# The setup of a two-layer graph network's first layer, computed between VectorE's steps of the node stage

## The edit

VectorE's serial pieces become functions of a step number, called at the end of its node steps: the biases in steps 0 to 3, the sender scales in 4 to 6, the checks of the edges' order and the gather indices in every second step from 8 to 48, the run lengths in 51, 54 and 57, and the choice masks in every second step from 60 to 90. The column of sender scales is written by VectorE, 7 steps late, and no longer by GpSimd. GpSimd reads the flag before it waits for the table's writes. ScalarE's node step is the same except for one root in step 6: in a step it still takes the root for the next group, evicts, and then waits for the column of the group 6 steps back before it issues that group's write.

```diff
-            def send_column(g):
-                if g >= 4:
-                    pool.wait_ge(S[f"t0_out{g % 4}"], 16 * (g // 4))
-                G.tensor_copy(ya[:, g % 4, :, D], c_send[:, g * T:g * T + T]).then_inc(S["n_col"], 1)
...
-                if g == 0:
-                    pool.wait_ge(S["tables_rdy"], 1)
-                if g >= 3:
-                    send_column(g - 3)
-            for g in range(GROUPS - 3, GROUPS):
-                send_column(g)
-
-            for k in range(4):
-                pool.wait_ge(S[f"t0_out{k}"], 16 * LAPS[k])
             pool.wait_ge(S["idx_rdy"], 1)
             bad_n = flag_of(pool)
             with pool.If(bad_n > 0):
                 general_gathers(pool, 0)
+            for k in range(4):
+                pool.wait_ge(S[f"t0_out{k}"], 16 * LAPS[k])
...
+            def sender_scale(step):
+                if step == 0:
+                    dve.wait_ge(S["hist_done"], GROUPS)
+                    link(V.tensor_copy(count_clamp[:, :], bank[3][:, 0:HIGH + 1]))
...
+                elif step == 2:
+                    dve.wait_ge(S["deg_sqrt"], 1)
+                    V.reciprocal(c_send[:, :], dsq[:, 0, :]).then_inc(S["tables_rdy"], 1)
...
+            def order_checks(step):
+                dve.wait_ge(S["setup"], chain[0])
+                if step == 0:
+                    dve.wait_ge(S["order_in"], 16 * 6)
+                    checked(V.tensor_tensor(badrow[:, 0, :], cur_i[:, :], next_i[:, :], ALU.is_gt))
+                elif step == 1:
+                    checked(V.reduce_max(bad[:, 0:1], badrow[:, 0, :], AX))
...
@@ at the end of VectorE's node_step
+                at = i * U + u
+                if at < 4:
+                    biases(at)
+                elif at < 7:
+                    sender_scale(at - 4)
+                c = grp(i, u, 7)
+                if c:
+                    m, mslot, mr = c
+                    need(dve, S[f"t0_out{mslot}"], 16 * mr)
+                    if m == 0:
+                        dve.wait_ge(S["tables_rdy"], 1)
+                    V.tensor_copy(ya[:, mslot, :, D], c_send[:, m * T:m * T + T]).then_inc(S["n_col"], 1)
+                if 8 <= at < 50 and at % 2 == 0:
+                    order_checks((at - 8) // 2)
+                if 50 <= at < 59 and at % 3 == 0:
+                    run_lengths((at - 51) // 3)
+                if 60 <= at < 92 and at % 2 == 0:
+                    choices((at - 60) // 2)
+
+            rounds(dve, node_step, 7)
+
             ring_places(link)
...
@@ TensorE's node_step
+                    if g == 0:
+                        pe.wait_ge(S["bias_rdy"], 1)
                     affine(bank[6 + slot % 2], 0, [(hT[:, slot % 2, :], wn[:, :])], S["n_mm"])
+                if i * U + u == 42:
+                    pe.wait_ge(S["bad_psum"], 1)
+                    mm(bank[1][:, 0:1], ones[:, :], bad[:, 4:5], start=True, stop=True).then_inc(S["bad_psum"], 1)
...
@@ ScalarE
-            act.wait_ge(S["deg_sum"], 1)
-            A(dsq[:, 0, :], deg[:, 0, :], ACT.Sqrt).then_inc(S["deg_sqrt"], 1)
-
             def node_step(i, u):
+                if i * U + u == 6:
+                    act.wait_ge(S["deg_sum"], 1)
+                    A(dsq[:, 0, :], deg[:, 0, :], ACT.Sqrt).then_inc(S["deg_sqrt"], 1)
```

More of the change, by code:

```diff
@@ L729, in _ @@
                 ins.then_inc(S["hot_rdy"], 1)
[L731 to L757, removed]
+            def checked(ins):
+                chain[0] += 1
+                ins.then_inc(S["setup"], 1)
+            def biases(step):
+                if step == 0:
+                    dve.wait_ge(S["consts_in"], 16 * 15)
+                    V.tensor_tensor(bsum[:, 0, :], brow[:, 0, :], brow[:, 2, :], ALU.add)
+                    link(V.tensor_tensor(bsum[:, 1, :], brow[:, 1, :], brow[:, 2, :], ALU.subtract))
+                    checked(V.tensor_copy(bpart[:, 0, :, :], bsum[:, :, :]))
+                elif step == 1:
+                    dve.wait_ge(S["setup"], chain[0])
+                    link(V.tensor_tensor(bres[:, :, :], bsum[:, :, :], bpart[:, 0, :, :], ALU.subtract))
+                    link(V.tensor_copy(bpart[:, 1, :, :], bres[:, :, :]))
+                    checked(V.tensor_tensor(bres[:, :, :], bres[:, :, :], bpart[:, 1, :, :], ALU.subtract))
+                elif step == 2:
+                    dve.wait_ge(S["setup"], chain[0])
+                    link(V.tensor_copy(bpart[:, 2, :, :], bres[:, :, :]))
+                    link(V.tensor_scalar(bsel[:, :, :], bpart[:, 0, :, :], ident[0:3, 0:1], None, ALU.mult))
+                    checked(V.scalar_tensor_tensor(bsel[:, :, :], bpart[:, 1, :, :], ident[0:3, 1:2],
+                                                   bsel[:, :, :], ALU.mult, ALU.add))
+                elif step == 3:
+                    dve.wait_ge(S["setup"], chain[0])
+                    link(V.scalar_tensor_tensor(bsel[:, :, :], bpart[:, 2, :, :], ident[0:3, 2:3],
+                                                bsel[:, :, :], ALU.mult, ALU.add))
+                    for j in range(T):
+                        ins = V.tensor_copy(bias4[:, :, j, :], bsel[:, :, :])
+                    ins.then_inc(S["bias_rdy"], 1)
@@ new lines, in sender_scale @@
+            def sender_scale(step):
+                if step == 0:
+                    dve.wait_ge(S["hist_done"], GROUPS)
+                    link(V.tensor_copy(count_clamp[:, :], bank[3][:, 0:HIGH + 1]))
+                    checked(V.scalar_tensor_tensor(count_steps[:, :], bank[1][:, 0:HIGH + 1], 0.5,
+                                                   count_clamp[:, :], ALU.mult, ALU.add))
+                elif step == 1:
+                    dve.wait_ge(S["setup"], chain[0])
+                    link(V.tensor_tensor(count_clamp[:, 0:HIGH], count_steps[:, 1:], count_steps[:, 0:HIGH],
+                                         ALU.subtract))
+                    V.scalar_tensor_tensor(deg[:, 0, :], count_clamp[:, 0:HIGH], 1.0, bank[2][:, 0:HIGH],
+                                           ALU.add, ALU.add).then_inc(S["deg_sum"], 1)
+                elif step == 2:
+                    dve.wait_ge(S["deg_sqrt"], 1)
+                    V.reciprocal(c_send[:, :], dsq[:, 0, :]).then_inc(S["tables_rdy"], 1)
@@ new lines, in order_checks @@
+            def order_checks(step):
+                dve.wait_ge(S["setup"], chain[0])
+                if step == 0:
+                    dve.wait_ge(S["order_in"], 16 * 6)
+                    checked(V.tensor_tensor(badrow[:, 0, :], cur_i[:, :], next_i[:, :], ALU.is_gt))
+                elif step == 1:
+                    checked(V.reduce_max(bad[:, 0:1], badrow[:, 0, :], AX))
+                elif step == 2:
+                    dve.wait_ge(S["a_psum"], 1)
+                    checked(V.tensor_scalar(a_f[:, :], bank[0][:, 0:TILES + 1], -1.0, 0.0, ALU.add, ALU.max))
+                elif step == 3:
+                    checked(V.tensor_tensor(badrow[:, 0, :], a_f[:, 1:TILES + 1], a_f[:, 0:TILES], ALU.subtract))
+                elif step == 4:
+                    checked(V.reduce_max(wide_f[:, :], badrow[0:1, 0, :].rearrange("p (g j) -> p g j", j=T), AX))
+                elif step == 5:
+                    checked(V.tensor_scalar(wide[:, :], wide_f[:, :], SPAN - 2.0, None, ALU.is_gt))
+                elif step == 6:
+                    checked(V.tensor_scalar(badrow[:, 1, :], badrow[:, 0, :], SPAN - 1.0, None, ALU.is_gt))
+                elif step == 7:
+                    checked(V.reduce_max(bad[:, 1:2], badrow[:, 1, :], AX))
+                elif step == 8:
+                    checked(V.tensor_tensor(badrow[:, 0, :], a_f[:, 0:TILES], group_tile[:, :], ALU.subtract))
+                elif step == 9:
+                    checked(V.tensor_scalar(badrow[:, 1, :], badrow[:, 0, :], -float(BACK), None, ALU.is_lt))
+                elif step == 10:
+                    checked(V.reduce_max(bad[:, 2:3], badrow[:, 1, :], AX))
+                elif step == 11:
+                    checked(V.tensor_scalar(badrow[:, 1, :], badrow[:, 0, :], float(AHEAD), None, ALU.is_gt))
+                elif step == 12:
+                    checked(V.reduce_max(bad[:, 3:4], badrow[:, 1, :], AX))
+                elif step == 13:
+                    V.reduce_sum(bad[:, 4:5], bad[:, 0:4], AX).then_inc(S["bad_psum"], 1)
+                elif step == 14:
+                    checked(V.tensor_scalar(part_i[:, :], src_i[:, :], P - 1, 2, ALU.bitwise_and,
+                                            ALU.logical_shift_left))
+                elif step == 15:
+                    checked(V.tensor_scalar(row_i[:, :], src_i[:, :], 7, T - 1, ALU.logical_shift_right,
+                                            ALU.bitwise_and))
+                elif step == 16:
+                    checked(V.tensor_tensor(part_i[:, :], part_i[:, :], row_i[:, :], ALU.bitwise_or))
+                elif step == 17:
+                    checked(V.tensor_single_scalar(row_i[:, :], src_i[:, :], ((1 << 16) - 1) & ~(T * P - 1),
```

(57 more changed lines are left out.)

## What the kernel has to compute

```python
h = jnp.maximum(_layernorm(x), 0.0)
transf = h @ W_node + b_node
edg = edges @ W_edge + b_edge
sender_degree = jax.ops.segment_sum(ones, senders, num_segments=n) + 1.0
receiver_degree = jax.ops.segment_sum(ones, receivers, num_segments=n) + 1.0
norm = rsqrt(sender_degree)[senders] * rsqrt(receiver_degree)[receivers]
msgs = norm[:, None] * relu(transf[senders] + edg)
agg = segment_sum(msgs, receivers) + relu(transf + root_emb) / receiver_degree[:, None]
x = x + relu(agg)
```

## Baseline

| what | value |
|---|---|
| time, median of 3 runs (lowest, highest) | 1366.17 us (1365.7, 1370.87) |
| the profiled execution: its time, its span | 1368.84 us, 1367.0 us |
| VectorE between its last one-hot and its first node step | 101.70 to 111.83 us |
| first `h` group on GpSimd | 114.43 us |
| `h` groups begin, late in the node stage | 291.57 and 293.44 us |
| VectorE's setup of layer 0 after its node steps | 295.25 to 331.07 us |
| TensorE begins layer 0 | 334.81 us |
| busy share of the span: PE, DVE, ACT, POOL | 88%, 84%, 72%, 74% |

### Its profile

The page is one execution under the profiler, slowest core; times in us unless marked ns, Lnnn a source line. Parts: engine busy times, 40 slices in busy tenths (PEclk is TensorE's granted clock), DMA queues, the critical chain, the costliest instruction groups (busy, mean ns, idle before and its releaser), DMA issues.

```text
span 1367.0 us, 35309 instructions
## 1 busy us (share of the span) xinstructions
PE 1198.3 (88%) x8474; PEld 978.6 (72%) x8474; DVE 1147.2 (84%) x4535; ACT 990.4 (72%) x3437; POOL 1012.7 (74%) x1327
## 2 busy tenths in 40 slices
PE   6895999994989889898889981799999999999997
PEld 3444777772767666666667761799988998989996
DVE  8997676777799999999988995588888888888887
ACT  6883777660688888888878784477777777777776
POOL 4875999987777777777777762777777777777771
PEclk9997999995999999999999995999999999999999
DMA  4003989963999999999999994255555555555553
GB/s 133 1 1 110 290 282 287 283 206 106 279 299 311 323 325 324 321 328 321 318 307 301 300 309 156 55 160 154 157 160 162 160 158 159 154 161 147 160 161 105
DMA packets 267868, 288.28 MB, mean 211 GB/s; under 512 B 27227, under 2 KB 179654, under 8 KB 267658
## 3 DMA queue, kind: packets, MB, share of 16 engines
q1 hardware_dynamic: 148490, 131.12, 32.0%
q10 hardware_dynamic: 94080, 102.99, 21.4%
q0 software_dynamic: 25088, 51.63, 15.1%
HBM read 182.66 MB, written 102.96 MB: 209 GB/s over the span
## 4 chain that ended last, share of the span: by engine, by line
PE 33%; DVE 23%; POOL 20%; issue 13%; DMA 6%; ACT 4%; DVEq 1%; ACTq 0%; SPq 0%; POOLq 0%
PE bank L1121 15%; PE bank L1077 12%; POOL h L647 8%; POOL ring L621 6%; POOL gath L621 5%; DVE v L930 4%; DVE gath L287 4%; DMA ring<-table,src_use 3%; DVE pick L876 3%; DVE low_hot L281 2%; DMA gath<-table,src_use 2%; PE bank L1199 2%; PE bank L1201 2%; DVE bnst L953 2%; DVE x L944 2%
## 5 line engine op out<-in xcount | busy, mean ns | idle before, releaser
L1121 PEld LDWEIGHTS bank<-ring,pick 128*128 128x128 f32 x3344 | 399.1, 194 | 153.8 <-issue 152.4
L1121 PE MATMUL bank<-ring,pick 128*128 x3344 | 425.5, 281 | 75.6 <-DMA ring<-table,src_use 27.5
L621 POOL DMA_INDIRECT ring<-table,src_use x392 | 374.4, 955 | 150.6 <-issue 140.2
L621 POOL DMA_INDIRECT gath<-table,src_use x392 | 383.4, 978 | 129.1 <-issue 120.9
L876 DVE TENSOR_TENSOR pick<-bank,rel 128x512 f32<-128x512 f32 x418 | 267.8, 685 | 112.6 <-PE bank L1121 88.7
L1347 ACT ACTIVATE agg<-bank,scales 128x128 f32<-128x128 f32 x392 | 112.1, 369 | 137.5 <-PE bank L1121 137.5
L647 POOL TENSOR_SCALAR h<-xb,rs,nb 128x128 f32<-128x128 f32 x392 | 173.8, 467 | 15.8 <-DVE nb L777 15.5
L1287 ACT ACTIVATE q<-ya,scales 128x128 f32<-128x128 f32 x392 | 125.3, 390 | 75.6 <-DVE scales L910 66.6
L1319 ACT ACTIVATE h<-x,bi,sc 128x128 f32<-128x128 f32 x392 | 161.3, 493 | 0.6 <-ACT h L1319 0.5
L1077 PE MATMUL bank<-w,hT 128*128 128x128 f32 x784 | 156.7, 282 | 4.9 <-DVE x L966 3.4
L1077 PE MATMUL bank<-w,aT 128*128 128x128 f32 x784 | 151.6, 275 | 0.0
(11 more groups left out here) (134 smaller groups left out, 2072.6 us busy)
## 6 DMA issues: line engine op xcount, KB each, us to landing
xb<-in_x SPq DMA_DIRECT2D x196, 256.0 KB, 4.8
table<-ya ACTq DMA_DIRECT2D x98, 258.0 KB, 4.3
ya<-table SPq DMA_DIRECT2D x98, 258.0 KB
edge<-in_edgeT SPq DMA_DIRECT2D x98, 256.0 KB
x_dram<-x ACTq DMA_DIRECT2D x98, 256.0 KB
table<-h ACTq DMA_DIRECT2D x98, 256.0 KB
xb<-x_dram SPq DMA_DIRECT2D x98, 256.0 KB
out<-x ACTq DMA_DIRECT2D x98, 256.0 KB
```

The costliest lines, as they stand in the source:

```text
L621: pool.indirect_dma_start(out=dst, out_offset=None, in_=table, in_offset=bass.IndirectOffsetOnAxis(ap=col, axis=0)).then_inc(landed, 16)
L1121: return mm(sums_out(layer, par, j), pick[:, par, k * T + j, :], ring_flat[:, k * w:][:, bass.ds(place[j], w)], start=k == 0 and j % in_ba ...
```

## On the chip

The kernel now needs 2.8% more time.

The changed kernel takes 1403.11 us (1400.38 to 1405.37, 4 runs), the kernel before took 1365.93 us in the same comparison: a ratio of 1.0275, with a 95% interval of 1.026 to 1.0291. It is slower by 37 us. The profiled execution has a span of 1403.6 us.

The account below looks back on a forecast made before the run. A VectorE-ScalarE loop was to bound the node stage: 92 turns of 2.13 us from 120.5 put the gathers at 330 against 310.8, 19 us late; 14 us of loss stay, giving 1380 us, 8 times in 10 between 1363 and 1390.

Parts of the forecast that it names:

- What paces the stage: Node stage: a wait ring between VectorE and ScalarE would replace GpSimd, which began an `h` group every 1.87 us, as pacer.
- The length of a turn: Node stage: step 1.31, copy about 0.1, write issue 0.34, 0.05 to root, 0.33 to reciprocal: 2.13 us.
- The start: Node stage: VectorE reaches step 7 no earlier than before, at about 120.5 us, with the same work ahead of it.
- The shadow: Node stage: interleaved checks of 0.6 us or less cost nothing; the run lengths stick out by some 1.5 us.
- The tail of the stage: Node stage's end: 1.8 us for `h`, about 6 to the last write at 326; gathers about 4 us later, at 330.
- What follows the first gather: Layer 0 onward: GpSimd's 8.2 us non-issue idle and layer 0's closer start absorb part of 19 us, leaving 14.
- The way to the other side: Node stage: write doesn't hold ScalarE, turn 1.79 us, gathers 9 us forward: 1357 us; chance of over 0.5% faster 0.13.

## Looking back

### Why the prediction was right about the loop and wrong in its size

The prediction was 1380 us with a range of 1363 to 1390; 1403.11 us lies outside it. The direction and the cause were forecast; the forecast loss was less than half of what came (14 us against 37 us).

The main cause of the measured loss is a loop over two engines: VectorE wrote the column of sender scales 7 steps late, ScalarE's table write 6 steps late waited for it, ScalarE's next root stood behind that write, and VectorE's next step began with that root. So the two engines ran one after the other. One turn of this takes 2.36 us, where a group took about 1.86 us before, and the stage has 98 groups; the gathers of layer 0, which can start only when the whole table is written and which pace what follows, began at 349.40 us instead of 310.82. With the column 6 steps late and nothing else different, the kernel took 1359.78 us instead of 1403.11 us (the kernel before took 1367.59 us beside it); with the write 7 steps late and the column left alone, 1357.38 us; with the column 7 steps late as the only part of the change on the kernel before, 1413.25 us, with the same turn of 2.36 us.

- **What paces the stage.** The prediction said that the loop would take over from GpSimd and TensorE. It did: TensorE's busy time between 200 and 280 us fell from 80.00 to 67.77 us, and rose to 78.65 us when the column came one step earlier.
- **The length of a turn** is the term that was mis-sized: forecast 2.13 us, measured 2.36 us. The sum took a step without waits (1.31) and a copy of 0.1, so 1.41 us from the reciprocal's start to the copy's end; the trace has 1.20 to the copy's start and 0.30 for the copy, 1.50. It allowed no time from the copy's end to the write's start, where there are 0.09 us (242.28 to 242.37), and took 0.33 us from the root's start to the reciprocal, where there are 0.39 (242.75 to 243.14). The 0.33 came from the last group of the kernel before; in the middle of its stage the two stood 0.39 us apart as well (240.70 to 241.09). The write's issue was right (0.34), and the step to the root 0.01 too long (0.04). The errors are 0.09 + 0.09 + 0.06 - 0.01 = 0.23 us, and 92 turns make 21 us of it. A loop has no slack that would hide an error in a term, so every 0.1 us counted 92 times.
- **The start.** VectorE's step 7, the first turn of the loop, was put at about 120.5 us and came at 118.95 us: the same VectorE work in another order, as forecast.
- **The shadow.** The setup pieces of up to 0.6 us were forecast to cost nothing beside the loop, and they don't: the turn is 2.36 us with and without them. The run lengths were put at 1.5 us and cost about 1: the turn with the scan took 3.34 us (230.25 to 233.59), the other two 2.42 and 2.35. From 118.95 us to the last group's step at 337.09 us the mean of the 92 turns is 2.37 us.
- **The tail of the stage.** From the last coefficients to the last write was put at 8 us and took 8.6 (337.31 to 345.94); the first gather then followed after 3.5 us (345.94 to 349.40), where 4 were forecast. The start of the gathers was forecast at 330 us and came at 349.4, and nearly all of that is the turn.
- **What follows the first gather.** The prediction let 5 of 19 us be absorbed, by GpSimd's idle time that was not its own issue (8.2 us) and by a layer 0 that starts closer behind its gathers. Of 38.6 us, the time kept 37.2. The 8.2 us were no slack: between 305 and 860 us they are 27 gaps of at most 0.3 us, as long as the issue gap between any two gathers, with another releaser's name on them. That TensorE began layer 0 12.0 us closer behind the gathers didn't shorten what follows by more than the traces differ among themselves (1054.2 us from the first gather to the end, 1056.2 before, and 1054.7 with the column alone moved to VectorE, where TensorE began 27.5 us behind the first gather). So the absorption is the second term that failed: it cost about 3.5 us of the miss of 23 us, the late gathers the rest.
- **The way to the other side**, a write that doesn't hold ScalarE and so no loop, was given 1357 us. The write does hold it (in the changed kernel it ends at 242.71, the root begins at 242.75, and a write that took 0.57 us instead of 0.34 made its turn 0.23 us longer). But with the loop opened by one step of slack, the kernel lands there: 1357.38 and 1359.78 us. So the rest of the change was priced about rightly: forecast to bring the first gather 9 us forward, it brings it 8.0 us (302.86 us).

### What to carry to other kernels

Where engines run a software pipeline with lags, follow each wait around: if A's step waits for B's, and B's later instruction of the same step feeds A's next step, count the lags around the ring, and where they leave no step of slack, the two engines run one after the other however idle both are; here one step of slack, made at either end, took 1403 us down to 1360 or 1357. The symptom in a profile is an instruction released by something that it doesn't read, as here the root by the column copy; what it stands behind in its engine's program is the real waiter. To price such a ring, take every handover from a row in which it was waited for, and multiply small errors by the number of turns.

### What the runs showed of the hardware

The copy of 128x4 values has no fixed length. Behind the same four statistics instructions its median is 0.31 us in the changed kernel and 0.19 us in the one with the write 7 steps late (0.16 and 0.15 at the least); in the changed kernel it took 0.17 us at 338.80 us, where no statistics run. What stretches it no run here shows. In the loop it counts: two turns of the changed kernel in which the copy took 0.20 and 0.19 us lasted 2.24 us (225.46 to 227.70) and 2.25 us (233.59 to 235.84), not 2.36.

While the scan over the run lengths runs, a GpSimd instruction stands still. The timeline of the changed kernel:

```profile
230.84 5.25 POOL L641 TENSOR_SCALAR h<-xb,rs,nb 128x128 f32<-128x128 f32 x8 [0.61 <-DVE nb L871]
...
231.65 2.01 DVE L828 TENSOR_TENSOR_SCAN aT<-agg,ones 98x895 f32<-98x895 f32 x1
```

Eight `h` instructions take 5.25 us instead of 2 x 1.75, and the longest single one 2.22 us, where the median is 0.45. With the column alone moved to VectorE, where the scan runs only after the last `h`, the longest takes 0.48 us. The SBUF — State Buffer page of the Trainium skill, in its section on SBUF's two separate sides, says that VectorE and GpSimd share a port pair as an exclusive lock, held for the whole of a VectorE instruction with two SBUF inputs against a GpSimd one that reads SBUF; the scan has two such inputs, and the trace agrees in that one `h` instruction is longer than the scan itself (2.01 us). The turn with the scan took 3.34 us, 1 us more than the others: VectorE's next reciprocal stands behind the scan (231.65 to 233.66).
